# A fused adaLN transformer layer: the first norm's shift added late through bias terms, and K, Q of heads 0 and 1 taken by chunk groups as the scales come in

## The chip, the cores and the metric

One Trainium2 chip, 8 NeuronCores; the program runs on all of them. Core 2b+s takes batch entry b; of its 2048 tokens it computes the outputs of one half (its own eight blocks of 128, interleaved with those of its partner) and the keys and values of all. Nothing is exchanged. The metric is the device time in microseconds (us) of the slowest core.

## The reference, cut to what matters

```
mod = (silu(c) @ Wmod).reshape(B, 6, 1, 2048)          # sa, ca, ga, sb, cb, gb
h = layernorm(x) * (1 + ca) + sa                       # x: (4, 2048, 2048)
q, k, v = h @ Wq, h @ Wk, h @ Wv;  g = sigmoid(h @ Wg) # 16 heads of 128
q, k = rope(q), rope(k)
o = g_cmp*compressed + g_slc*selected blocks + g_swa*window   # three attentions
x = x + ga' * (o @ Wo)                                 # ga', gb': kept at 0.25 or more in size
h = layernorm(x) * (1 + cb) + sb
x = x + gb' * ((gelu(h @ W1) * (h @ W2)) @ W3)
```

Since h = hs + sa with hs = layernorm(x)*(1+ca), every product h @ W is hs @ W plus the row sa @ W, which is the same for all tokens. RoPE is linear, so a bias b on k becomes, after it, cos*b + sin*swap(b).

## The kernel before, in words

All large operands are bf16 in SBUF, channels in partitions: `hT` is [128, 16 chunks, 2048 tokens], own tokens first (token windows w = 0, 1 of 512), the others in w = 2, 3. Each engine has its own program written out in order; semaphores join them.

*Load and norm.* SP loads x in 16 steps k (4 windows of 4 chunk groups, 1 MB each) through a ring of three. VectorE casts a step into `hT` (`cast`, `xc_rdy`), ScalarE squares it (`square`, `sq_rdy`), TensorE sums both over channels by products with ones (`stats`, `st_ps`, banks 4 and 5). `moments` and `ln_mid` make mean and 1/std, `normalise` subtracts and multiplies, `modulate` scales and shifts chunk by chunk (`h_own` for w 0 and 1, `h_oth` for w 2 and 3).

*Modulation.* wmod comes in 24 slabs of 512 columns, [128, 16, 512], 4 MB in HBM and cast to bf16 on the way. The first eight are needed for the first norm: slabs 4 to 7 give ca (the scales), slabs 0 to 3 sa (the shifts). POOL loads them in 32 pieces through a ring of six (`wm0`); `gemv` multiplies a piece by the replicated silu(c); `mod_out` on VectorE folds the result to a column of `modv` (`mod_ev`). `MOD_ORDER` alternates scale and shift slabs. The other 16 are loaded one per attention stage (`mod_load`) and multiplied in its slot M.

*Windows.* A window is one projection output of 512 tokens of K or Q of one head (16 products of 128x512), or of 256 tokens of V of a head pair (32 of 128x256); there are 14 ahead of the attention (`UP_ORDER`), all of head 0 and pair 0, and up to 10 in each attention stage (`STAGE_WINS`). Windows alternate between banks 0 and 1, so window i waits for the evacuation of i-2 (`win_ev`). ScalarE evacuates (`evac`: three copies for K and Q, one for V), VectorE applies RoPE (`rope`) and takes block means of K (`kmean`).

*Attention.* Stage h is a list of slots on TensorE: W (window scores), S (scores by key block), C and T (the compressed scores and the block choice of head h+1), VC (block means of V), OT, and M. ScalarE takes exponentials, VectorE masks, selects and merges. `_plan` spreads a stage's windows evenly over its slots, so that the projections of head h+1 fill TensorE while head h's attention waits for the others. Before stage 0 come the slots VC, C, T of head 0.

*POOL's queue.* Its program is a single order of DMA issues: `kq_load` (ring of three for the wq and wk tiles), `mod_load(h+1)`, `v_load` (one buffer for wv), each behind a wait. What stands behind a wait there is issued late.

*After the attention* come the output projection, the second norm and the feed-forward part; nothing of these is touched.

## Time and profile before

| | us |
|---|---|
| median of 3 runs | 2500.79 (2500.76 to 2500.98) |
| the profiled execution, its own time | 2496.92 |
| its span on core 3, the slowest | 2495.4 (cores: 2488.9 to 2495.4) |
| TensorE busy | 2319.1 (93%) |
| VectorE, ScalarE, POOL busy | 1235.6, 633.9, 324.6 |
| granted TensorE clock, mean | 0.964 of full |
| HBM read, written | 396.97 MB, 41.94 MB |

Times in the rows are us from the start of the span on core 3, durations of one instruction in groups are ns. "Idle before" tells how long the engine stood before an instruction and who released it. A line of the timeline joins instructions of one kind that follow each other. The tiles of SBUF are views of one buffer, so they all carry the name ARENA; the line number tells them apart. L649 is `gemv`, L669 a K or Q window, L662 a V window, L764 the slot M, L699 the gate product, L794 the value products; on VectorE L1119 and L1123 are `normalise`, L1127 `modulate`, L1131 and L1134 `mod_out`, L1222 the first step of `select`; on ScalarE L950 is `square`, L978 to L980 `evac` of K and Q, L1001 the sigmoid; on POOL L535 is `mod_load`, L513 `v_load`, L561 and L571 the sums for the second norm.

### The profile page before, as it was taken

What the parts mean: (1) busy time and instruction counts of PE and PEld (TensorE: products, weight loads), DVE (VectorE), ACT (ScalarE), POOL (GpSimd) and SP (SyncE); (2) the same over time, 40 slices, a digit from 0 to 9 for tenths busy, and PEclk for the clock granted to TensorE, in tenths of its full rate; (3) what the DMA queues carried; (4) which work ended last, traced back from release to release, by engine and by line L of the source; (5) the groups of instructions that cost most, each with busy time, mean ns of one, the idle gap of its engine ahead of it and who ended that gap; (6) DMA issues with size and microseconds to landing.
All of it is one profiled execution on the core that took longest, in us unless ns stands there. A gap on an engine that the chain in (4) does not pass through costs nothing.

```text
span 2495.4 us, 38927 instructions; the slowest of 8 cores (2488.9 to 2495.4 us)
## 1 busy us (share of the span) xinstructions
PE 2319.1 (93%) x13476; PEld 1219.2 (49%) x13476; DVE 1235.6 (50%) x2577; ACT 633.9 (25%) x1015; POOL 324.6 (13%) x479
## 2 busy tenths in 40 slices
PE   4456999999999999989989999999999999999998
PEld 1114566666666666644434444444444444444443
DVE  2427444455544445452856642566326672267621
ACT  3004444455544444451131100111001110011100
POOL 1110100110000001016700012000110001100011
PEclk8568899999999999989989999999999999999999
DMA  9992434354543434477614689356893478843577
GB/s 221 160 189 85 77 52 69 52 84 69 87 69 52 69 52 74 68 148 203 131 37 77 106 133 168 59 99 101 137 154 61 92 120 139 139 76 72 98 117 120
DMA packets 70030, 256.69 MB, mean 103 GB/s; under 512 B 8400, under 2 KB 8912, under 8 KB 58576
## 3 DMA queue, kind: packets, MB, share of 16 engines
q0 software_dynamic: 58896, 218.33, 54.0%
q1 hardware_dynamic: 10944, 35.87, 4.3%
q8 instruction: 115, 1.88, 0.3%
q14 instruction: 75, 0.61, 0.1%
HBM read 396.97 MB, written 41.94 MB: 176 GB/s over the span
## 4 chain that ended last, share of the span: by engine, by line
PE 83%; DVE 7%; DMA 6%; issue 3%; ACT 1%; DVEq 0%; POOL 0%; SPq 0%; ACTq 0%; POOLq 0%
PE pb L891 27%; PE pb L925 18%; PE pb L669 13%; PE pb L662 8%; DMA ARENA<-wmod 3%; PE pb L727 3%; PE pb L837 3%; PE pb L794 2%; PE pb L729 2%; DMA ARENA<-xw 2%; PE pb L878 2%; PE pb L764 2%; DMA ARENA<-wu 1%; DVE ARENA L1119 1%; DVE ARENA L1353 1%
## 5 line engine op out<-in xcount | busy, mean ns | idle before, releaser
L891 PE MATMUL pb<-ARENA 128*128 128x512 bf16 x3360 | 726.4, 379 | 3.1 <-DVE ARENA L1363 1.9
L891 PEld LDWEIGHTS pb<-ARENA 128*128 128x128 bf16 x3360 | 328.3, 98 | 400.7 <-issue 10.1
L925 PE MATMUL pb<-ARENA 128*128 128x512 bf16 x2048 | 442.7, 379 | 0.0
L1436 DVE TENSOR_TENSOR ARENA<-pb,ARENA 128x512 f32<-128x512 f32 x420 | 286.3, 688 | 208.8 <-PE pb L891 208.1
L669 PE MATMUL pb<-ARENA 128*128 128x512 bf16 x1536 | 374.2, 384 | 10.0 <-DVE ARENA L1127 10.0
L925 PEld LDWEIGHTS pb<-ARENA 128*128 128x128 bf16 x2048 | 200.4, 98 | 241.6
L1011 ACT ACTIVATE ARENA<-pb 128x512 bf16<-128x512 f32 x352 | 210.2, 598 | 314.5 <-PE pb L729 265.9
L1490 DVE TENSOR_SCALAR ARENA<-pb,modv 128x512 f32<-128x512 f32 x128 | 94.1, 749 | 337.8 <-DMA outT<-ARENA 188.2
L662 PE MATMUL pb<-ARENA 128*128 128x256 bf16 x2048 | 249.3, 273 | 0.0
L669 PEld LDWEIGHTS pb<-ARENA 128*128 128x128 bf16 x1536 | 147.1, 99 | 167.3 <-issue 19.0
L662 PEld LDWEIGHTS pb<-ARENA 128*128 128x128 bf16 x2048 | 197.5, 98 | 42.2
L1081 ACT ACTIVATE ARENA<-pb 128x512 f32<-128x512 f32 x60 | 35.9, 598 | 678.7 <-PE pb L891 437.1
L1090 ACT ACTIVATE ARENA<-ARENA 128x512 bf16<-128x512 f32 x120 | 75.8, 632 | 259.7 <-DVE ARENA L1436 259.7
L535 POOL DMA_DIRECT2D ARENA<-wmod x128 | 67.6, 560 | 526.4 <-PE pb L764 526.3
L727 PE MATMUL pb<-ARENA 128*128 128x512 bf16 (+3 forms) x384 | 124.1, 332 | 7.2 <-DVEq L1135 5.5
L586 POOL DMA_DIRECT2D ARENA<-wu x64 | 34.2, 538 | 704.0 <-PE pb L891 619.0
L794 PE MATMUL pb<-ARENA 128*128 128x129 bf16 x1152 | 114.2, 223 | 1.6 <-DVE ARENA L1277 1.6
L729 PE MATMUL pb<-ARENA 128*128 128x512 bf16 (+3 forms) x384 | 115.3, 322 | 0.0
L837 PE MATMUL pb<-ARENA 128*128 128x512 bf16 x512 | 111.0, 379 | 1.3 <-ACT ARENA L1026 1.3
L649 PE MATMUL pb<-ARENA 128*128 128x512 bf16 x128 | 52.3, 563 | 61.2 <-DMA ARENA<-wmod 40.0
L794 PEld LDWEIGHTS pb<-ARENA 128*128 128x128 bf16 x1152 | 90.0, 99 | 39.0 <-issue 3.3
L978 ACT ACTIVATE ARENA<-pb 128x512 bf16<-128x512 f32 x96 | 57.3, 597 | 161.4 <-PE pb L669 159.7
(134 smaller groups left out, 2040.0 us busy)
## 6 DMA issues: line engine op xcount, KB each, us to landing
ARENA<-wu POOLq DMA_DIRECT2D x64, 1024.0 KB, 11.6
ARENA<-wmod POOLq DMA_DIRECT2D x128, 256.0 KB, 10.7
...
ARENA<-xw SPq DMA_DIRECT2D x16, 1024.0 KB, 15.0
...
```

The source lines that it names most:

```text
L662: mm = e.matmul(pjb(wi)[:, (u // 16) * 256:(u // 16) * 256 + 256], hT[:, dc, t * 128:(t + 1) * 128], wv_sb[:, dc, :], start=(dc == 0), sto ...
L669: mm = e.matmul(pjb(wi)[:], wqk_sb[:, (2 * h + (kind == "Q")) % 3, dc, :], hT[:, dc, w * 512:(w + 1) * 512], start=(dc == 0), stop=(dc == 15))
L727: mm = e.matmul(b[:, col:col + width], kr[:, hb, c * 128:(c + 1) * 128], qr[:, hb, j0 * 128:(j0 + nj) * 128], start=True, stop=False)
L729: mm = e.matmul(b[:, col + off:col + width], eexp[:, c * 128:(c + 1) * 128], T[:, hb, jm * 128:(j0 + nj) * 128], start=False, stop=True)
L794: mm = e.matmul(obk(j)[:, 0:129], pt[:, col + t * 128:col + t * 128 + 128], v_sb[:, vb, c, ho:ho + 129], start=False, stop=end)
L837: mm = e.matmul(pb[wob[i % 4]][:], wo_sb[:, dc, ec, :], oT[:, ec, hf * 512:(hf + 1) * 512], start=(ec == 0), stop=(ec == 15))
L891: mm = e.matmul(bank[:], lhs(k), rhs(k), start=(k == 0), stop=(k == 7))
L925: mm = e.matmul(bank[:], wl_sb[:, l % 4, hl, :], act[:, hl, hf * 512:(hf + 1) * 512], start=(hl == 0), stop=(hl == 15))
L1011: e.activation(P[:, s.e % NP_RING, :], b[:], AF.Exp, scale=KAPPA).then_inc(S["px"], 1)
L1090: e.activation(gel_sb[:, 4 * (p % 2) + k, :], cts[:, k, :], AF.Gelu_apprx_tanh).then_inc(S["ge"], 1)
L1436: e.tensor_tensor(out, pb[place(v, prod) % 8][:], other, ALU.add).then_inc(S["fv"], 1)
L1490: e.tensor_scalar(stage[:, l % 2, hf * 512:(hf + 1) * 512], pb[place_down(i) % 8][:], modv[:, 80 + dc:81 + dc], None, ALU.mult).then_inc(S ...
```

## The change

1. The scales come first (`MOD_ORDER`). The pieces are now 0.5 MB each in a ring of eight (`wm`, the one of the later slabs), `gemv` takes two products for each. SP may start on x steps 8 to 10 after 22 pieces (it was the sixth folded slab).
2. `h_own` means scaled only. After slab 3 of the scales the first six windows (K and Q of head 0 and K of head 1, own tokens) are taken in four groups of four chunks, into six banks at once (0, 1, 4 to 7), each group behind its chunks' scaling.
3. The order behind it is new. Windows V 0 to 3 and the gate product (bank 6) come before the statistics of steps 8 to 15; the other tokens are scaled by `rest`, a subtraction and one scalar_tensor_tensor a chunk.
4. The four shift slabs are loaded after x step 11 is cast and multiplied between the windows. Each is copied into `sarep`, and `bias` makes sa @ W for K, Q of heads 0 and 1, V of pair 0 and the gate, in bank 7 (312 columns).
5. `UP_ORDER` has 20 windows: all of head 1's K and Q too. Stage 0 keeps four V windows, which begin at its 14th slot (`el[13:]`). A fourth tile (`wqx`) holds wq of head 1.
6. The biases are put in afterwards: K and Q by two scalar_tensor_tensor each over the roped tensors (`fix(0)` before stage 0, `fix(1)` inside it), their block means after that; V by four additions on POOL (`v_fix`); the gate by an addition ahead of the sigmoid (`gpre`).
7. For the heads from 2 on, h itself gets the shift: once all 20 windows are through, VectorE adds it to chunks 0 to 5 (`hf_d`, in slots of stage 0) and POOL to chunks 6 to 15 (`hf_p`, ahead of its DMA issues of stage 0). Window 20 waits for both.

```diff
-UP_ORDER = [("K", 0, 0), ("K", 0, 1), ("Q", 0, 0), ("Q", 0, 1), ("V", 0, 0), ("V", 0, 1), ("V", 0, 2),
-            ("V", 0, 3), ("K", 0, 2), ("V", 0, 4), ("V", 0, 5), ("K", 0, 3), ("V", 0, 6), ("V", 0, 7)]
+UP_ORDER = [("K", 0, 0), ("K", 0, 1), ("Q", 0, 0), ("Q", 0, 1), ("K", 1, 0), ("K", 1, 1),
+            ("V", 0, 0), ("V", 0, 1), ("V", 0, 2), ("V", 0, 3),
+            ("K", 0, 2), ("V", 0, 4), ("V", 0, 5), ("K", 0, 3), ("V", 0, 6), ("V", 0, 7),
+            ("K", 1, 2), ("K", 1, 3), ("Q", 1, 0), ("Q", 1, 1)]
+NUP = len(UP_ORDER)
...
+            if h == 0:
+                el = el[13:]
...
-MOD_ORDER = [4, 0, 5, 1, 6, 2, 7, 3]
+MOD_ORDER = [4, 5, 6, 7, 0, 1, 2, 3]
...
-        return pb[wi % 2]
+        return pb[(0, 1, 4, 5, 6, 7)[wi]] if wi < 6 else pb[wi % 2]
+
+    def bank_turn(wi):
+        return wi - 1 if wi >= 8 else max(wi - 5, 0)
...
-                e.wait_ge(S["mod_ev"], 6)
+                e.wait_ge(S["m_part"], 22)
...
+            if 4 <= ld <= 6:
+                e.wait_ge(S["b_ps"], 1)
...
+        for k in range(4):
+            mod_load(k - 8)
+            if k < 3:
+                kq_load(k)
...
+        v_load(0)
+        kq_load(3)
+        e.wait_ge(S["xc_rdy"], 12)
+        for k in range(4, 8):
+            mod_load(k - 8)
...
+        bv = bsb[:, 8:264].rearrange("p (a n) -> p a n", a=2).unsqueeze(1).broadcast_to([128, 4, 2, 128])
+        e.wait_ge(S["bsb"], 1)
+        e.wait_ge(S["win_ev"], v_last(0) + 1)
+        for w in range(4):
+            t = v_sb[:, 0, 4 * w:4 * w + 4, :].rearrange("p t (a n) -> p t a n", a=2)[:, :, :, 0:128]
+            e.tensor_tensor(t, t, bv, ALU.add).then_inc(S["v_fix"], 1)
+        e.wait_ge(S["win_ps"], NUP)
+        e.wait_ge(S["g_ps"], 1)
+        e.wait_ge(S["mod_ev"], 8)
+        for dc in range(HPOOL, 16):
+            e.tensor_scalar(hT[:, dc, :], hT[:, dc, :], modv[:, dc:dc + 1], None, ALU.add
+                            ).then_inc(S["hf_p"], 1)
...
+                if h > 0:
+                    kq_load(2 * h + 3)
                 mod_load(h + 1)
             if h % 2 == 0 and h < 14:
                 v_load(h // 2 + 1)
...
+        def bias(cg):
+            e.wait_ge(S["sa_rdy"], cg + 1)
+            if cg == 0:
+                e.wait_ge(S["win_ev"], 6)
+                e.wait_ge(S["wqx_ld"], 16)
+                e.wait_ge(S["wg_ld"], 16)
+            bb = pb[7]
+            for dc in range(4 * cg, 4 * cg + 4):
+                for k, (kind, h) in enumerate((("K", 0), ("Q", 0), ("K", 1), ("Q", 1))):
+                    e.matmul(bb[:, 2 * k:2 * k + 2], kq_w(kind, h)[:, dc, :], sarep[:, dc, 0:2],
+                             start=(dc == 0 and k == 0), stop=False)
+                e.matmul(bb[:, 8:264], sarep[:, dc, :], wv_sb[:, dc, :], start=False, stop=False)
+                mm = e.matmul(bb[:, 264:312], sarep[:, dc, :], wg_sb[:, dc, :], start=False, stop=(dc == 15))
+            if cg == 3:
+                mm.then_inc(S["b_ps"], 1)
...
+                if bank_turn(wi) > 0:
+                    e.wait_ge(S["win_ev"], bank_turn(wi))
+                if wi == NUP:
+                    e.wait_ge(S["hf_d"], HPOOL)
+                    e.wait_ge(S["hf_p"], 16 - HPOOL)
...
+            gemv(2 * k)
+            gemv(2 * k + 1)
+        for i in range(16, 32):
             gemv(i)
-        e.wait_ge(S["h_own"], 16)
-        for wi in range(6):
+        for cg in range(4):
+            e.wait_ge(S["h_own"], 4 * cg + 4)
+            for wi in range(6):
+                for u in range(8 * cg, 8 * cg + 8, 2):
+                    proj(wi, u)
+        for wi in range(6, 10):
             window(wi)
-        for k in range(8, 12):
-            stats(k)
-        window(6)
-        window(7)
-        for k in range(12, 16):
-            stats(k)
         e.wait_ge(S["wg_ld"], 16)
+        e.wait_ge(S["win_ev"], 5)
         for j in range(8):
             for dc in range(16):
                 mm = e.matmul(pb[6][:, j * 48:(j + 1) * 48], hT[:, dc, j * 128:(j + 1) * 128],
                               wg_sb[:, dc, :], start=(dc == 0), stop=(dc == 15))
         mm.then_inc(S["g_ps"], 1)
+        e.wait_ge(S["win_ev"], 4)
+        for k in range(8, 12):
+            stats(k)
         e.wait_ge(S["h_oth"], 16)
-        for wi in range(8, 11):
+        for wi in range(10, 13):
             window(wi)
+        for k in range(12, 16):
+            stats(k)
+        for i in range(32, 40):
+            gemv(i)
         e.wait_ge(S["h_oth"], 32)
-        for wi in range(11, 14):
+        for wi in range(13, 16):
+            window(wi)
+            if wi == 14:
+                for i in range(40, 48):
+                    gemv(i)
+        for i in range(48, 56):
+            gemv(i)
+        bias(0)
+        bias(1)
+        for i in range(56, 64):
+            gemv(i)
+        window(16)
+        bias(2)
+        bias(3)
+        for wi in range(17, 20):
...
+                if p == 0:
+                    e.wait_ge(S["v_fix"], 4)
...
+        for wi in range(8):
             evac(wi)
         for k in range(8, 12):
             square(k)
-        evac(4)
-        evac(5)
+        evac(8)
+        evac(9)
         ln_mid(2)
-        for k in range(12, 16):
+        for k in range(12, 14):
             square(k)
-        evac(6)
-        evac(7)
+        for wi in range(10, 13):
+            evac(wi)
+        for k in range(14, 16):
+            square(k)
         ln_mid(3)
-        e.wait_ge(S["g_ps"], 1)
-        e.activation(gat[:], pb[6][:, 0:384], AF.Sigmoid).then_inc(S["g_rdy"], 1)
-        for wi in range(8, 14):
+        for wi in range(13, 17):
+            evac(wi)
+        e.wait_ge(S["bsb"], 1)
+        e.activation(bsw[0:64], bsb[64:128, 0:8], AF.Copy)
+        e.activation(bsw[64:128], bsb[0:64, 0:8], AF.Copy).then_inc(S["bsw"], 1)
+        e.wait_ge(S["g_pre"], 1)
+        e.activation(gat[:], gpre, AF.Sigmoid).then_inc(S["g_rdy"], 1)
+        for wi in range(17, 20):
...
+        def shift_first(m):
+            mod_first(m)
+            cg = m - 4
+            e.tensor_copy(sarep[:, 4 * cg:4 * cg + 4, :],
+                          modv[:, 4 * cg:4 * cg + 4].unsqueeze(2).broadcast_to([128, 4, 128])
+                          ).then_inc(S["sa_rdy"], 1)
...
+        for m in range(4):
+            mod_first(m)
+            ci(e.tensor_scalar(onepc[:, 4 * m:4 * m + 4], modv[:, 16 + 4 * m:20 + 4 * m], 1.0, None, ALU.add))
+            cw(e)
+            for dc in range(4 * m, 4 * m + 4):
+                t = hT[:, dc, 0:1024]
+                e.tensor_scalar(t, t, onepc[:, dc:dc + 1], None, ALU.mult).then_inc(S["h_own"], 1)
...
+        def rest(w):
+            e.wait_ge(S["rstd_rdy"], w + 1)
+            for cg in range(4):
+                t = hT[:, 4 * cg:4 * cg + 4, w * 512:(w + 1) * 512]
+                ci(e.tensor_tensor(t, t, mrep.unsqueeze(1).broadcast_to([128, 4, 512]), ALU.subtract))
+            for dc in range(16):
+                t = hT[:, dc, w * 512:(w + 1) * 512]
+                if dc % 4 == 0:
+                    cw(e)
+                e.scalar_tensor_tensor(t, t, onepc[:, dc:dc + 1], rstd, ALU.mult, ALU.mult
+                                       ).then_inc(S["h_oth"], 1)
...
+        for wi in range(6):
             rope(wi)
         for k in range(8, 12):
             cast(k)
         moments(2)
-        normalise(2)
-        cw(e)
-        for dc in range(16):
-            modulate(dc, 1024, 1536, "h_oth")
+        rest(2)
         for k in range(12, 16):
             cast(k)
+        e.wait_ge(S["h_oth"], 16)
         moments(3)
-        normalise(3)
-        cw(e)
-        for dc in range(16):
-            modulate(dc, 1536, 2048, "h_oth")
-        rope(8)
-        rope(11)
+        rest(3)
+        rope(10)
+        shift_first(4)
+        rope(13)
+        for m in range(5, 8):
+            shift_first(m)
+        rope(16)
+        e.wait_ge(S["b_ps"], 1)
+        e.wait_ge(S["sq_rdy"], 16)
+        e.tensor_copy(bsb, pb[7][:, 0:312]).then_inc(S["bsb"], 1)
+        e.wait_ge(S["bsb"], 1)
+        e.engine_nop().then_inc(S["ones_v"], 1)
+
+        def fix(h):
+            if h == 0:
+                e.wait_ge(S["bsw"], 1)
+            cw(e)
+            for dst, n, c in ((kr, NT, 4 * h), (qr, OT, 4 * h + 2)):
+                t = dst[:, h, :]
+                ci(e.scalar_tensor_tensor(t, cos_sb[:, 0:n], bsb[:, c:c + 1], t, ALU.mult, ALU.add))
+                cw(e)
+                ci(e.scalar_tensor_tensor(t, sin_sb[:, 0:n], bsw[:, c:c + 1], t, ALU.mult, ALU.add))
+                cw(e)
+            e.engine_nop().then_inc(S["kq_fix"], 1)
+            for w in range(4):
+                kmean(h, w)
+
+        fix(0)
+        e.wait_ge(S["g_ps"], 1)
+        e.tensor_tensor(gpre.rearrange("p (j n) -> p j n", n=48), pb[6][:, 0:384].rearrange("p (j n) -> p j n", n=48),
+                        bsb[:, 264:312].unsqueeze(1).broadcast_to([128, 8, 48]), ALU.add).then_inc(S["g_pre"], 1)
+        for wi in range(17, 20):
+            rope(wi)
...
-            for s in STAGES[h]:
+            for n, s in enumerate(STAGES[h]):
                 slot_dve(s)
+                if h == 0 and n == 12:
+                    fix(1)
+                if h == 0 and 4 <= n < 4 + HPOOL:
+                    if n == 4:
+                        e.wait_ge(S["win_ps"], NUP)
+                        e.memset(v_sb[:, 1].rearrange("p t (b n) -> p t b n", b=2)[:, :, :, 128:130], 1.0)
+                    dc = n - 4
+                    e.tensor_scalar(hT[:, dc, :], hT[:, dc, :], modv[:, dc:dc + 1], None, ALU.add
+                                    ).then_inc(S["hf_d"], 1)
                 for wi in todo:
                     rope(wi)
```

## Rows read from the trace of the kernel before

**Rows 1.** Busy time of each engine in stage 0: us, PE, PEld, DVE, ACT, POOL, clock, DMA, GB/s.

```profile
271.00:329.30 58.30, 58.29 (x436) 37.38 (x437) 24.77 (x77) 27.56 (x47) 5.83 (x11) 0.96 0.47 74
```

**Rows 2.** Timeline of TensorE, 84 to 171 us: start, length, line, operation, idle before.

```profile
85.92 8.29 PE L649 MATMUL pb<-ARENA 128*128 128x512 bf16 x24 [21.22 <-DVEq L1135]
...
95.51 1.02 PE L649 MATMUL pb<-ARENA 128*128 128x512 bf16 x4 [1.30 <-DMA ARENA<-wmod]
...
125.22 1.86 PE L649 MATMUL pb<-ARENA 128*128 128x512 bf16 x4 [1.56 <-DMA ARENA<-wmod]
...
170.79 15.46 PE L669 MATMUL pb<-ARENA 128*128 128x512 bf16 x64 [3.86 <-DVE ARENA L1127]
```

**Rows 3.** Timeline of VectorE, first fold of a slab, and the memsets.

```profile
84.17 0.68 DVE L1131 TENSOR_TENSOR ARENA<-pb,identf_sb 128x512 f32<-128x512 f32 x1
...
170.52 0.17 DVE L1189 MEMSET ARENA<- 128x128 bf16 x1
...
175.95 0.48 DVE L1195 MEMSET ARENA<- 128x512 bf16 x1 [0.15 <-issue]
```

**Rows 4.** Timeline of VectorE: moments, subtraction, the first select.

```profile
200.96 0.69 DVE L1107 TENSOR_SCALAR ARENA<-pb 128x512 bf16<-128x512 f32 x1 [2.14 <-PE pb L638]
...
204.94 4.63 DVE L1119 TENSOR_TENSOR ARENA<-ARENA 128x2048 bf16<-128x2048 bf16 x4 [1.70 <-ACT ARENA L959]
...
266.62 0.42 DVE L1222 TENSOR_TENSOR ARENA<-pb,ARENA 128x256 f32<-128x256 f32 x1 [5.71 <-PE pb L736]
```

**Rows 5.** Timeline of TensorE: gate products, window 11.

```profile
230.15 3.40 PE L699 MATMUL pb<-ARENA 128*128 128x48 bf16 x128
...
250.09 6.40 PE L669 MATMUL pb<-ARENA 128*128 128x512 bf16 x16 [6.09 <-DVE ARENA L1127]
```

**Rows 6.** Timeline of ScalarE: the sigmoid and the first activation of evacuation 8.

```profile
234.32 1.28 ACT L1001 ACT_TABLE_LOAD   x1
...
237.16 0.60 ACT L978 ACTIVATE ARENA<-pb 128x512 bf16<-128x512 f32 x1 [1.05 <-PE pb L669]
```

**Rows 7.** Groups by line and shape (SQUARE, VectorE, POOL): busy us, mean ns, idle before.

```profile
L950 ACT ACTIVATE ARENA<-ARENA 128x2048 bf16<-128x2048 f32 x16 | 30.2, 1907 | 49.0 <-DMA ARENA<-xw 29.1 <-PE pb L638 19.9
...
L1111 DVE SCALAR_TENSOR_TENSOR ARENA<-pb,ARENA 128x512 f32<-128x512 f32 x4 | 2.8, 692 | 0.4
...
L1258 DVE SCALAR_TENSOR_TENSOR ARENA<-pb,dsc,ARENA 128x128 f32<-128x128 f32 x128 | 44.9, 351 | 14.8 <-DVE ARENA L1256 1.8
...
L1358 DVE TENSOR_TENSOR ARENA<-ARENA 128x512 bf16<-128x512 bf16 x16 | 6.8, 425 | 2.0 <-DVE ARENA L1350 0.5
...
L1353 DVE TENSOR_TENSOR ARENA<-ARENA 128x512 bf16<-128x512 bf16 x16 | 18.2, 1139 | 1.7
...
L561 POOL TENSOR_TENSOR ARENA<-ARENA 128x512 f32<-128x512 f32 x30 | 41.0, 1366 | 33.5 <-DVE ARENA L1334 33.3
...
L571 POOL CAST ARENA<-ARENA 128x512 bf16<-128x512 f32 x2 | 1.2, 610 | 0.0
```

**Rows 8.** Timeline of TensorE in stage 0, up to the M of stage 1.

```profile
271.01 0.27 PE L716 MATMUL pb<-ARENA 128*128 128x128 bf16 x1 [1.15 <-DVE ARENA L1284]
...
276.59 3.62 PE L764 MATMUL pb<-ARENA 128*128 128x512 bf16 x16
...
305.69 0.60 PE L662 MATMUL pb<-ARENA 128*128 128x256 bf16 x4
...
324.06 1.69 PE L662 MATMUL pb<-ARENA 128*128 128x256 bf16 x14
...
329.31 3.62 PE L764 MATMUL pb<-ARENA 128*128 128x512 bf16 x16
```

**Rows 9.** POOL's timeline and DMA issues (KB, us to landing), 276 to 304 us.

```profile
277.73 4.22 POOL L535 DMA_DIRECT2D ARENA<-wmod  x8 [20.17 <-PE pb L764]
281.88 0.60 POOL L513 DMA_DIRECT2D ARENA<-wv  x1
...
ARENA<-wv POOLq DMA_DIRECT2D x1, 1024.0 KB, 20.9
```

113 lines of the change are left out of this document (48 added, 65 removed).

## The prediction

> **What bounds the kernel now.** I read three views in this order: the timeline of TensorE from the start, to find where it stands still; what it waits for there; and the busy time of each stretch, to see where a stall ends and steady work begins. The part that the change touches is the head, up to the second slot M (the projection of a modulation slab inside an attention stage), which starts at 276.6 us in stage 0 and at 329.3 us in stage 1 [rows 8]. Behind it nothing is changed, and TensorE is nearly always busy there: stage 0 already has 58.3 busy us in 58.3 [rows 1]. So a shift of the M of stage 1 is a shift of the end, and I forecast that one start.
>
> The head has two bounds. Up to 170.8 us it is the load of wmod: 32 pieces of 1 MB in HBM (4 MB a slab). From 95.5 to 125.2 us nine pieces follow each other, 29.7 us, or 3.3 us for each MB, with TensorE waiting for each [rows 2]. The first window of h starts at 170.8, released by VectorE's last scaling [rows 2]. From there to stage 0 (first scores at 271.0 [rows 8]) it is a chain through the two norms of the other half of h; TensorE stands 6.1 us before window 11, at 250.1 [rows 5].
>
> **A: the scales alone before the first windows.** Half of the 32 MB is off the front. Before 84 us nothing changes: x comes at its pace, the first piece of slab 2 waits for `mod_ev` 1 (TensorE stood 21.2 us for it [rows 2]), and that for VectorE, which reaches its first fold at 84.2 behind two normalisations [rows 3]. New in front of it are the memsets, 5.9 us (170.5 to 176.4) [rows 3], so the fold ends at 84.2+5.9+1.5 = 91.6. The eight pieces of slab 2 are in by then; those of slab 3 are issued from about 92.5 and are 4 MB. With them start, at 96.5 (`m_part` 22 in SP's queue, which was `mod_ev` 6), 3 MB of x. All 7 MB need 2+7x3.3 = 25 us, to 117.6, the pieces alone 15, to 107.7. The queues share, so I take 115 for the last piece, 116 for the first window: 55 us earlier.
>
> **B: six windows by chunk groups, then V 0 to 3.** The 96 matmuls need 0.24 us each at first (64 in 15.5 [rows 2]), so 22.4 us, to 138.4. The scaling of the last four chunks (about 4 us) hides behind the first three groups. Six evacuations of three 0.6 us activations [rows 6] keep ScalarE busy to 145. A V window is as many columns as the 16 products of M, 3.45 to 3.6 us [rows 8]: with 0.5 of waiting V 3 ends at 152.7, the gate products (3.4 [rows 5]) at 156.1. The squares of k=10 and 11 wait for `st_ps` 9 and 10, which now lie behind all that: statistics of k=8 to 157.8, two squares of 1.9 [rows 7] to 161.7, the last products to 163.1. As before, 4.1 us pass to the subtraction (moments at 201.0, subtraction at 204.9, less 0.1 [rows 4]) and 4.7 in it: 171.9. Then 16 scalar_tensor_tensor of 128x512. None of this form, all operands in SBUF, is in the trace: 692 ns with one in PSUM, 425 for a bf16 tensor_tensor [rows 7]. Next to each other each costs 0.08 less, so between 5.5 and 9.9 us; I take the slow end, since the nearest row by operation is that. The norm ends at 181.8, and TensorE has had nothing for 18.7 us; before, windows 6 and 7 lay there. The same again: K(0,2), V 4, V 5 (the first at low clock 6.4 instead of 3.45, as at 250.1 [rows 5]) to 195.3; statistics 12 to 15 with the squares of 14 and 15 behind three evacuations, to 202.2; slab 4's products to 205.8; second norm (4.1+4.7+9.9+about 0.2) to 221.1. TensorE stands 15 us.
>
> **C: the shift slabs come back.** K(0,3) and V 6 end at 231, slab 5's products at 234.4, V 7 at 237.9. POOL may issue the pieces of slab 6 only as those of slab 5 are consumed, from 231.4. From there 16 pieces of 0.5 MB are a pure transfer of 2+8x3.3 = 28.4 us: slab 7 is complete at 259.8. TensorE has only two biases (2 us) meanwhile, 20 us idle. K(1,2) at low clock, bias 2 and 3 (48 products of few columns; 128 of 48 columns are 3.4 us [rows 5]) end at 269. No row has a matmul of 2 columns: from the 0.027 us of a 48-column one to four times that, the four biases are 3 to 10 us, taken 4 as the nearest row is that one.
>
> **D: the correction, which now holds the last window.** The copy of the biases, two tiny activations, then `fix(0)`: two scalar_tensor_tensor of 2048 and two of 1024 columns. From 351 ns at 128 and 692 at 512 [rows 7] these are 2.06 and 1.15 us, 6.8 with waits; 3 if they went like a bf16 tensor_tensor of SBUF, and 16 if contention tripled them (below). Four means and the cast add 3.0, `gpre` 0.55. Behind `g_pre` in ScalarE's queue stand the sigmoid (table 1.28 [rows 6], itself 0.5) and then evacuation 17, and window 19 needs the bank of window 17: `win_ev` 18. With 3 us of contention: 270.3+9.8+3.0+0.7+1.9+1.8 = 287.5. TensorE has been done with window 18 since 276. Window 19 in low clock ends at 293.9. Evacuation, rope (3.1), select and T (266.6 to 271.0, 4.4 [rows 4, 8]) and two W slots without windows between them put the M of stage 0 at 302.4, before 276.6: 26 us late.
>
> On contention the rows speak against this change: the same tensor_tensor of 128x512 is 1139 ns in the half of the second norm that runs beside POOL's gathers and 425 in the other [rows 7]. `v_fix` (four POOL additions of 1024, 2x1.37 each, 11 us) falls on `fix(0)`, and POOL's ten additions on stage 0. The Trainium skill (GPSIMD Engine Reference, Specifications) says why: GpSimd's SBUF interfaces are shared with a VectorE instruction that has two SBUF inputs or runs in a two-port mode. It would have `fix(0)` slowed throughout, by up to 2.7 times, which makes the sum 8 us longer than with my 3.
>
> **E: stage 0, shorter in windows, held by POOL.** Six windows of 3.45 leave it, 20.7 us. But the V windows of head pair 1 need their weights, and in POOL's program these stand behind ten additions of 2048 columns which wait for `win_ps` 20, the end of window 19, and behind the eight issues of `mod_load(1)`. A one-input POOL row: cast 128x512 0.61 us [rows 7]; ten of 2048 in proportion, less some fixed part, are 21.5. Two-input additions, 1.37 us for 512 [rows 7], give 55: the upper end. Lower end 10 us, if bf16 went at twice the columns. In stage 0 before, the first piece is issued at 277.7, wv at 281.9, landing 20.9 later, 302.8: 25.1 us after the first issue [rows 9]. So 293.9+21.5+25.1 = 340.5. M ends at 306, and VectorE's added work there is some 15 us, so the slots ahead of the first V unit are over by 320 to 325 and TensorE waits 16 to 20 us. From V's start to its end 4 windows and 11 slots take 19.9 us (305.7 to 325.6), and 3.7 more pass to the M of stage 1 [rows 8]; 3 us of low clock come on top: 367.1. Before: 329.3. **Sum: 37.8 us later.** VectorE's six additions, `fix(1)` and the memset lie under the wait for wv; without that cover their 15 us would be on the path, since bare slots have no windows to fill them.
>
> The profiled execution took 2496.9 us (span 2495.4); with 37.8 it is 2534.7. The median of the runs is 2500.8, 3.9 above it: 2538.6, so 2539.
>
> The Trainium skill (GPSIMD Engine Reference, Elementwise — side-by-side cycle accounting) has short one-input bodies at 1.03 cycles of 1.2 GHz a column; by that alone ten additions would be an estimated 18 to 19 us, and the sum 3 us less; no row of before has such an addition.
>
> **Rivals.** (1) *The V weights are in time.* If POOL's additions are quick (1 us each) and the eight pieces do not delay wv, stage 0 is M 3.5, VectorE's 15.5, V's stretch 19.9 and 3.7, or 42.6 instead of 52.7: M of stage 1 at 345.0, 15.7 us late, 2516. For it: nothing but POOL's own order holds wv. Against: wv has had 25 us in every even stage [rows 9]. (2) *POOL's additions run at the two-input rate*, or are held by VectorE: 55 us for 21.5, TensorE waits 33 us more, 2572. For it: 1139 against 425 ns [rows 7]. Against: one tensor input only. (3) *The head is shorter than I sum it.* Place: the two norms and the slab chain. If the new VectorE form runs at the bf16 rate (4.4 us less in each norm, 4 in `fix(0)`), x doesn't hold slab 3 (7 us), no contention (3) and the clock rises at once (9), stage 0 begins 32 us sooner than I say, 6 before the old one; with (1) on top the time is 2485. It decides from where the gains in the head pass the 15.7 us that (1) leaves; alone, with wv late, they leave 2507. For it: 55 us won at the front are sure. Against: it needs five things at once. (4) *It doesn't do what it says*: the first windows wait for slab 3 until VectorE's scaling is done on all chunks, so that nothing overlaps; since gemv 16 to 31 stand ahead of the first group in TensorE's program this is nearly so already, and costs 3 us: inside my range.
>
> **How the numbers follow.** My forecast, with the sizes around it, 0.51; (1) 0.14; (2) 0.12; (3) 0.23, of which 0.17 ends faster by over 0.2% (5 us, about what can be told from no change), 0.04 within it and 0.02 slower. Faster 0.17, same 0.04, slower 0.79. The likeliest gives 2539, its own range 2520 to 2560. The whole range leaves out the faster side and what of (2) goes beyond its sum: 2502 to 2572.
>
> **What would show it.** First window of h at 116 (109 to 118); TensorE idle before K(0,2) and before V/K(0,3), 19 and 15 us, ended by VectorE; a run of products each ended by a wmod transfer from 231 to 260; window 19 held by an evacuation; the first V unit of stage 0 held by wv for 20 us, with POOL's additions at 2.15 us. It is wrong if stage 1's M starts before 329 us, if wv does not end TensorE's wait in stage 0, or if the stages behind differ in length from before.

## The result and the profile after

The changed kernel takes 2585.48 and 2586.92 us in the two of its runs that are compared, against 2500.8 us (median) for the kernel before on the same chip: 1.034 times the time before, 95% interval 1.031 to 1.037, or 85 us slower. The forecast was 2539, 38 us slower, range 2502 to 2572. The direction was right, the size was not, and the time lies above the range. The profiled execution is that of 2585.48 us, span 2583.9 on core 7. In some executions a die ran at a lower clock than the other; they are left out, and where a profiled one of an experiment was of that kind I compare distances between two instructions on a core of the other die.

The page of after, first lines:

```profile
span 2583.9 us, 39279 instructions; the slowest of 8 cores (2569.0 to 2583.9 us)
PE 2324.8 (90%) x13572; PEld 1222.6 (47%) x13572; DVE 1291.9 (50%) x2590; ACT 632.7 (24%) x1017; POOL 412.6 (16%) x525
```

TensorE is busy for 5.7 us more than before (2319.1), in a span 88.5 us longer, so the loss is waiting. The biggest jump is POOL's: 88 us more busy time (VectorE has 56 more). TensorE's timeline of after, its waits in the head and the two M slots (columns as in [rows 2]; a row at the edge of the stretch that was asked for counts only the instructions inside it). In after, L682 is `gemv`, L721 a K or Q window, L714 a V window, L841 the slot M, L848 and L871 products of the attention that wait for VectorE:

```profile
94.41 5.39 PE L682 MATMUL pb<-ARENA 128*128 128x512 bf16 x16 [25.51 <-DVEq L1219]
...
120.83 1.01 PE L682 MATMUL pb<-ARENA 128*128 128x512 bf16 x2 [4.65 <-DMA ARENA<-wmod]
...
125.65 14.65 PE L721 MATMUL pb<-ARENA 128*128 128x512 bf16 x60
...
192.73 5.72 PE L721 MATMUL pb<-ARENA 128*128 128x512 bf16 x16 [19.88 <-DVE ARENA L1295]
232.22 6.44 PE L721 MATMUL pb<-ARENA 128*128 128x512 bf16 x16 [16.42 <-DVE ARENA L1295]
...
274.66 1.01 PE L682 MATMUL pb<-ARENA 128*128 128x512 bf16 x2 [0.24 <-DMA ARENA<-wmod]
...
306.78 5.03 PE L721 MATMUL pb<-ARENA 128*128 128x512 bf16 x16 [17.18 <-ACT ARENA L1057]
...
351.28 0.59 PE L871 MATMUL pb<-ARENA 128*128 128x129 bf16 x4 [11.99 <-DVE ARENA L1403]
363.09 0.27 PE L848 MATMUL pb<-ARENA 128*128 128x129 bf16 x1 [10.03 <-DVE ARENA L1386]
...
395.69 2.29 PE L714 MATMUL pb<-ARENA 128*128 128x256 bf16 x10 [21.03 <-DMA ARENA<-wv]
...
420.61 3.62 PE L841 MATMUL pb<-ARENA 128*128 128x512 bf16 x16
```

The last row is the M of stage 1, which stood at 329.31 [rows 8]. It is 91.3 us late. The M of stage 2 follows 56.4 us behind it (477.03); before, that distance was 56.4 too (385.75 less 329.31). Over the eight cores the mean M of stage 1 moved by 89.7 us and the mean span by 87.5, so to about 2 us nothing is lost or won from there on, and the start I forecast was the right one to forecast. The M of stage 0 starts at 325.5 (276.6 before): 49 of the 91 us are lost in the head, 42 within stage 0. How full that stage is, from its M to the next (columns as in [rows 1]):

```profile
325.50:420.60 95.10, 42.76 (x332) 29.02 (x333) 54.79 (x71) 15.84 (x28) 49.59 (x19) 0.69 0.31 45
```

and before, from M to M:

```profile
276.60:329.30 52.70, 52.70 (x417) 34.79 (x416) 23.92 (x75) 26.36 (x45) 5.83 (x11) 1.00 0.52 81
```

TensorE had no gap there; now it is busy for 43 us of 95, at a granted clock of 0.69. VectorE is busy for 31 us more than before and POOL for 44. POOL's timeline of after shows what it does there (L565 is `v_fix`):

```profile
284.77 13.17 POOL L565 TENSOR_TENSOR ARENA<-ARENA 128x1024 bf16<-128x1024 bf16 x4 [8.03 <-DVE ARENA L1317]
312.11 57.13 POOL L570 TENSOR_SCALAR ARENA<-ARENA,modv 128x2048 bf16<-128x2048 bf16 x10 [14.17 <-PE pb L721]
369.21 4.30 POOL L546 DMA_DIRECT2D ARENA<-wmod  x8
373.43 0.60 POOL L539 DMA_DIRECT2D ARENA<-wv  x1
```

L570 are the ten shift additions: 5.71 us each, where I had put 2.15. The issue of wv (L539), which [rows 9] show at 281.88, comes at 373.43. And VectorE beside them, three kinds of its instructions in stage 0:

```profile
338.01 8.05 DVE L1431 TENSOR_SCALAR ARENA<-ARENA,modv 128x2048 bf16<-128x2048 bf16 x2
...
352.15 5.84 DVE L1431 TENSOR_SCALAR ARENA<-ARENA,modv 128x2048 bf16<-128x2048 bf16 x1
358.18 3.40 DVE L1379 TENSOR_TENSOR dsc<-dsc,gat 128x3 f32<-128x3 f32 x1
363.19 0.75 DVE L1431 TENSOR_SCALAR ARENA<-ARENA,modv 128x2048 bf16<-128x2048 bf16 x1
...
369.09 0.16 DVE L1379 TENSOR_TENSOR dsc<-dsc,gat 128x3 f32<-128x3 f32 x1
```

The same addition takes 0.75 us or 5.84, and a product of three columns 3.40 us while POOL adds and 0.16 at 369.1, as POOL's last addition ends. TensorE's waits of 12.0 and 10.0 us stand behind such instructions. So there are three suspects for stage 0, all of them POOL's additions: they hold POOL's queue (wv late), they hold VectorE, and the first V window of stage 0 waits for them by its own semaphore (`hf_p`; they end 43.8 us behind M). In the head there are three: x and wq/wk beside the last slab of scales, ScalarE's order (window 19 waits 17.2 us for an evacuation), and POOL's `v_fix` beside `fix(0)`.

### The profile page after: what moved, and what is told of

The parts are those of the page before. It is cut to its first block, busy times and chain, and to the rows that moved or that the text cites. A ratio compares the mean times of both kernels' runs of the same rounds, so it can differ in the third digit from the quotient of the medians.

```text
span 2583.9 us, 39279 instructions; the slowest of 8 cores (2569.0 to 2583.9 us)
## 1 busy us (share of the span) xinstructions
PE 2324.8 (90%) x13572; PEld 1222.6 (47%) x13572; DVE 1291.9 (50%) x2590; ACT 632.7 (24%) x1017; POOL 412.6 (16%) x525
## 4 chain that ended last, share of the span: by engine, by line
PE 81%; DVE 7%; DMA 5%; issue 4%; ACT 2%; POOL 1%; DVEq 0%; ACTq 0%; POOLq 0%; SPq 0%
PE pb L970 27%; PE pb L1004 17%; PE pb L721 12%; PE pb L714 8%; DMA ARENA<-wmod 3%; PE pb L916 2%; PE pb L800 2%; PE pb L871 2%; PE pb L802 2%; PE pb L957 2%; PE pb L841 2%; DMA ARENA<-wv 1%; DVE ARENA L1295 1%; DVE ARENA L1488 1%; DVE ARENA L1485 1%
## 5 line engine op out<-in xcount | busy, mean ns | idle before, releaser
L970 PEld LDWEIGHTS pb<-ARENA 128*128 128x128 bf16 x3360 | 328.0, 98 | 401.3 <-issue 10.7
L721 PE MATMUL pb<-ARENA 128*128 128x512 bf16 x1536 | 375.5, 386 | 53.5 <-DVE ARENA L1295 36.3
L714 PE MATMUL pb<-ARENA 128*128 128x256 bf16 x2048 | 250.6, 273 | 21.5 <-DMA ARENA<-wv 21.0
L721 PEld LDWEIGHTS pb<-ARENA 128*128 128x128 bf16 x1536 | 148.1, 99 | 215.7 <-issue 68.6
L714 PEld LDWEIGHTS pb<-ARENA 128*128 128x128 bf16 x2048 | 197.8, 98 | 65.1 <-issue 22.8
L546 POOL DMA_DIRECT2D ARENA<-wmod x192 | 102.8, 560 | 748.1 <-PE pb L841 515.0
L871 PE MATMUL pb<-ARENA 128*128 128x129 bf16 x1152 | 114.6, 223 | 16.0 <-DVE ARENA L1403 13.5
L871 PEld LDWEIGHTS pb<-ARENA 128*128 128x128 bf16 x1152 | 90.1, 100 | 54.0 <-issue 20.4
L916 PE MATMUL pb<-ARENA 128*128 128x512 bf16 x512 | 111.0, 379 | 1.3 <-ACT ARENA L1110 1.3
L682 PE MATMUL pb<-ARENA 128*128 128x512 bf16 x128 | 45.3, 482 | 72.9 <-DMA ARENA<-wmod 47.4
## 6 DMA issues: line engine op xcount, KB each, us to landing
ARENA<-wl POOLq DMA_DIRECT2D x64, 512.0 KB, 13.5
ARENA<-wq POOLq DMA_DIRECT2D x16, 512.0 KB, 11.6
```

Of the source, the lines that this page charges most:

```text
L546: e.dma_start(out=wm[:, i % 8], in_=wmod[MOD_ORDER[8 + k] if k < 0 else 8 + k, :, 2 * part:2 * part + 2, :]).then_inc(S[f"wm_{i % 8}"], 16)
L714: mm = e.matmul(pjb(wi)[:, (u // 16) * 256:(u // 16) * 256 + 256], hT[:, dc, t * 128:(t + 1) * 128], wv_sb[:, dc, :], start=(dc == 0), sto ...
L721: mm = e.matmul(pjb(wi)[:], kq_w(kind, h)[:, dc, :], hT[:, dc, w * 512:(w + 1) * 512], start=(dc == 0), stop=(dc == 15))
L871: mm = e.matmul(obk(j)[:, 0:129], pt[:, col + t * 128:col + t * 128 + 128], v_sb[:, vb, c, ho:ho + 129], start=False, stop=end)
L916: mm = e.matmul(pb[wob[i % 4]][:], wo_sb[:, dc, ec, :], oT[:, ec, hf * 512:(hf + 1) * 512], start=(ec == 0), stop=(ec == 15))
L970: mm = e.matmul(bank[:], lhs(k), rhs(k), start=(k == 0), stop=(k == 7))
```

## The experiments

In what follows "first window" is the start of the first window of h, M0 and M1 the M slots of stages 0 and 1. In after, on core 7, the first window stands at 125.65, M0 199.8 us behind it, M1 295.0. These vary from core to core: over the eight cores of after the first window starts at 122.0 to 127.2, M1 286.4 to 297.4 us behind it (mean 292.8), and from M0 to M1 it is 90.1 to 95.3 us (mean 93.3). So where one core is compared with another, some us are scatter, and I give the range over the cores beside it. Experiments 1 to 4 ran on one chip, 5 to 8 on a second, 9 and 10 on a third, each with the kernel before beside them; the change itself was not run again beside them.

**1. The additions on VectorE** (`e1_dve_adds`)

```
-HPOOL = 6
+HPOOL = 16
 # VectorE, stage 0:
-                if h == 0 and 4 <= n < 4 + HPOOL:
-                    dc = n - 4
+                if h == 0 and 4 <= n < 12:
+                    for dc in (2 * n - 8, 2 * n - 7):
 # POOL: the loop of ten tensor_scalar removed; TensorE: window 20's wait for hf_p removed
```

> Changed kernel with all sixteen shift additions of stage 0 on VectorE (two per slot, slots 4 to 11), none on POOL. POOL then issues the stage-0 pieces of wmod right behind the products of M (about 327 to 331 us) and wv lands about 353 instead of 395.7 us: I expect 2585.5 - 42 = 2543 us (2533 to 2553), and VectorE's small operations of stage 0 back at their usual 0.16 to 0.4 us. Rival: stage 0 is bound by VectorE anyway, ten more additions fill what POOL's absence frees, and less than 15 us is won (over 2570).

**2. V weights first** (`e2_v_first`): `v_load(1)` moved ahead of POOL's additions.

```
             e.tensor_tensor(t, t, bv, ALU.add).then_inc(S["v_fix"], 1)
+        v_load(1)
...
-            if h % 2 == 0 and h < 14:
+            if h % 2 == 0 and 0 < h < 14:
                 v_load(h // 2 + 1)
```

> Changed kernel with only the load of wv for pair 1 issued ahead of POOL's ten additions; these stay on POOL. If the load behind the additions is a cost of its own, the first V window of stage 0 starts at the end of the additions, about 369 us instead of 395.7: 2585.5 - 26 = 2559 us (2553 to 2566). Rival: the additions alone set the start and the load is covered; then no change (2583 or more).

**3. Both** (`e3_both`): the edits of 1 and 2 together.

> Both: additions on VectorE and wv ahead of everything. Nothing of POOL's is then late in stage 0 and only VectorE's work (sixteen additions of 0.8 us, fix(1) of 10 us, merges) can hold it: stage 1's M at about 370 instead of 420.6 us, 2535 us (2525 to 2545). Rival (VectorE is the bound of stage 0): within 3 us of the run with the additions on VectorE alone.

Profiled: 2540.65 us (1; expected 2543), 2588.24 (2; expected 2559; four cores at a granted clock of 0.956 to 0.958 end at 2548 to 2558, the four at 0.945 to 0.947 at 2583 to 2587), 2564.40 (3; expected 2535; four cores at 0.960 to 0.963 end at 2528 to 2537, the others, at 0.951 and 0.952, at 2559 to 2563). Ratios to before: 1.014 (0.993 to 1.035), 1.028 (1.023 to 1.032) and 1.019 (1.015 to 1.024). The cores' clocks differ and the intervals are wide, so the distances decide:

| | core | first window | M0 | M1 | M0 to M1 | first window to M1 |
|---|---|---|---|---|---|---|
| after | 7 | 125.65 | 325.47 | 420.61 | 95.1 | 295.0 |
| 1, on VectorE | 1 | 126.48 | 320.90 | 376.58 | 55.7 | 250.1 |
| 2, V weights first | 1 | 120.36 | 313.55 | 386.83 | 73.3 | 266.5 |
| 3, both | 7 | 121.03 | 311.30 | 367.55 | 56.3 | 246.5 |

From M0 to M1 the cores agree well: 55.2 to 56.4 us in the first kernel, 72.6 to 73.3 in the second, 55.5 to 56.4 in the third. From the first window to M1 the first kernel is 45 us shorter than after (44 by the means of eight cores). The second is 28.5 shorter by this core, which is the earliest of its eight; by the four cores at the higher clock (266.5 to 272.8) it is 23. With the weights early and the additions still on POOL, stage 0 takes 73.3 us, and no transfer ends a wait of TensorE in it; VectorE does. TensorE's waits in the second kernel, its first V window, and POOL's additions:

```profile
339.48 0.59 PE L872 MATMUL pb<-ARENA 128*128 128x129 bf16 x4 [15.35 <-DVE ARENA L1404]
351.29 0.27 PE L849 MATMUL pb<-ARENA 128*128 128x129 bf16 x1 [10.04 <-DVE ARENA L1387]
357.25 0.27 PE L849 MATMUL pb<-ARENA 128*128 128x129 bf16 x1 [4.62 <-DVE ARENA L1387]
...
362.67 1.80 PE L715 MATMUL pb<-ARENA 128*128 128x256 bf16 x10
...
300.19 57.26 POOL L571 TENSOR_SCALAR ARENA<-ARENA,modv 128x2048 bf16<-128x2048 bf16 x10 [14.82 <-PE pb L722]
```

Without additions on POOL these waits are 3.03, 2.46 and 2.05 us (the third kernel). In the first kernel, VectorE's sixteen cost this:

```profile
330.29 2.74 DVE L1424 TENSOR_SCALAR ARENA<-ARENA,modv 128x2048 bf16<-128x2048 bf16 x4
```

0.68 us each, eleven for all sixteen, where POOL took 57 for ten. And the third shows nothing over the first in stage 0 (56.3 and 55.7): once POOL is free, wv is not late. Of the 39.4 us between after and the first kernel (M0 to M1), 21.8 go when wv is early, and the other 17.6 only when the additions leave POOL (20.4 and 17.1 by the means of eight cores). So the late weights had covered a second cost of the additions.

What makes up the 17.6 is not separated by these runs. In the second kernel the additions end at 357.45, 43.9 us behind M0, and the first V window, which may not start before that (`hf_p`), starts at 362.67, 49.1 behind M0; in the third it starts at 337.71, 26.4 behind M0. VectorE's waits ended last, but with VectorE free V would have come at most 5.2 us sooner: the other 17.5 of the 22.7 us would have stood by the wait for the additions alone. A kernel with the additions on POOL and without that wait in the way was not run.

**4. The front** (`e4_front`): x steps 8 to 10, wv and the fourth wq/wk tile wait until all 32 scale pieces are used.

```
-                e.wait_ge(S["m_part"], 22)
+                e.wait_ge(S["m_part"], 32)
...
+        e.wait_ge(S["m_part"], 32)
         v_load(0)
         kq_load(3)
```

> Changed kernel in which x steps 8 to 10, wv of pair 0 and wq of head 1 are issued only after slab 3's last piece is consumed (6 MB taken out of the transfer that the first window waits for). My theory: the first window of h starts at about 111 instead of 125.7 us, and the rest moves with it as far as the late loads allow: 2585.5 - 12 = 2574 us (2569 to 2580). Rival: the 6 MB only come back as a wait before V 0 (which needs wv about 22 us later) and before the statistics of x step 11, and less than 4 us is won.

Measured: 2571.66, 2571.71 and 2597.95 us (expected 2574), ratio 1.025 (1.011 to 1.039). On core 3 the first window is at 112.06 and M1 at 406.35, 294.3 us behind it: what is won at the front passes through, and no wait comes back for it. The eight cores have the first window at 111.0 to 113.4, 12.4 us sooner than after by the mean. From slab 2's first product to the first window it is 18.9 to 20.1 us, for 28.3 to 31.4 in after, 11 us less by the mean: that is the transfer of slab 3, which is now used at the pace at which it comes. The start of slab 2's products (92.81 here) scatters by 2 to 5 us from core to core in each of these kernels.

```profile
92.81 6.71 PE L683 MATMUL pb<-ARENA 128*128 128x512 bf16 x18 [27.35 <-DVEq L1220]
...
111.25 1.01 PE L683 MATMUL pb<-ARENA 128*128 128x512 bf16 x2 [0.28 <-DMA ARENA<-wmod]
112.06 2.34 PE L722 MATMUL pb<-ARENA 128*128 128x512 bf16 x5
```

**5. ScalarE's order** (`e5_act_order`)

```
+        evac(17)
+        evac(18)
         e.wait_ge(S["g_pre"], 1)
         e.activation(gat[:], gpre, AF.Sigmoid).then_inc(S["g_rdy"], 1)
-        for wi in range(17, 20):
-            evac(wi)
+        evac(19)
```

> Changed kernel with evacuations 17 and 18 ahead of the wait for g_pre and the sigmoid on ScalarE, nothing else. If that order holds window 19, its 17 us of idle time ahead of window 19 go, POOL's additions start 14 to 16 us earlier, and the end moves by as much: stage 1's M some 15 us earlier in the distance from the first window of h, about 2571 us. Rival: the correction on VectorE holds stage 0 anyway (C waits for the means of K, which are done at 302 us) and less than 5 us is won.

Measured: 2566.1, 2567.1 and 2569.2 us (expected 2571), ratio 1.029 (1.027 to 1.031). TensorE on core 3:

```profile
296.06 3.62 PE L827 MATMUL pb<-ARENA,banda_sb 128*128 128x260 bf16 x16 [5.03 <-POOL ARENA L565]
302.70 0.38 PE L811 MATMUL pb<-kcmp,ARENA 128*128 128x32 bf16 x8 [3.02 <-DVE kcmp L1249]
317.39 1.01 PE L819 MATMUL pb<-ident_sb,ARENA 128*128 128x128 bf16 x8 [14.31 <-DVE ARENA L1358]
```

The wait ahead of window 19 is gone, and VC waits for `v_fix` instead (5.03). M0 comes only 4.1 us sooner (195.7 us behind the first window), because POOL's additions, which now start at 295.90, fall on the select (14.31 us of waiting for its last step). M1 comes 16.6 us sooner, 278.3 behind the first window (16.5 by the means of eight cores). So the order did cost what was said, but by way of POOL: POOL's additions wait for the end of window 19.

**6. `v_fix` on VectorE, behind `gpre`** (`e7_vfix_dve`): the four additions of 128x1024 moved from POOL's program to VectorE's.

> Changed kernel with the four additions of V's bias moved from POOL to VectorE, behind gpre. If their running together stretched fix(0), its four instructions fall from 3.7, 4.0, 2.9, 2.9 us to about 2.34 and 1.28 us each, as in fix(1), 6.2 us less in all, and window 19 starts 6 us sooner after the biases. Rival: the form has that price by itself the first time; then they stay within 1 us.

Measured: 2576.65 us in the one run that is compared. VectorE in after (`fix(0)`):

```profile
285.25 3.72 DVE L1327 SCALAR_TENSOR_TENSOR ARENA<-ARENA 128x2048 bf16<-128x2048 bf16 x1 [0.69 <-ACT ARENA L1083]
289.08 3.96 DVE L1329 SCALAR_TENSOR_TENSOR ARENA<-ARENA 128x2048 bf16<-128x2048 bf16 x1
293.14 2.89 DVE L1327 SCALAR_TENSOR_TENSOR ARENA<-ARENA 128x1024 bf16<-128x1024 bf16 x1
296.13 2.89 DVE L1329 SCALAR_TENSOR_TENSOR ARENA<-ARENA 128x1024 bf16<-128x1024 bf16 x1
```

and in this kernel (core 6), with POOL silent:

```profile
280.83 2.35 DVE L1321 SCALAR_TENSOR_TENSOR ARENA<-ARENA 128x2048 bf16<-128x2048 bf16 x1 [0.69 <-ACT ARENA L1077]
283.29 2.35 DVE L1323 SCALAR_TENSOR_TENSOR ARENA<-ARENA 128x2048 bf16<-128x2048 bf16 x1
285.75 1.28 DVE L1321 SCALAR_TENSOR_TENSOR ARENA<-ARENA 128x1024 bf16<-128x1024 bf16 x1
287.14 1.28 DVE L1323 SCALAR_TENSOR_TENSOR ARENA<-ARENA 128x1024 bf16<-128x1024 bf16 x1
...
292.36 4.62 DVE L1338 TENSOR_TENSOR ARENA<-ARENA 128x1024 bf16<-128x1024 bf16 x4
```

`fix(0)` takes 7.6 us instead of 13.8, as expected, and `v_fix` 4.6 us on VectorE where POOL needed 13.2. TensorE waits 11.0 us for window 19 instead of 17.2. M1 comes 6.1 us sooner (288.9 behind the first window; 6.9 by the means of eight cores).

**7. One addition of POOL where nothing needs it** (`e6_pool_alone`): a single extra `tensor_scalar` of 2048 columns on POOL, ahead of `v_fix`, its result unused.

> Changed kernel with one more POOL addition of 2048 columns (h chunk 0 plus a column, into unused space) at about 277 us, where VectorE stands idle for 5 us. It measures the price of POOL's addition alone. If 5.7 us each in stage 0 is contention with VectorE, it takes 2 to 2.6 us here; if it is the instruction's own price, 5.3 to 5.7 us.

POOL, and then VectorE's copy of a shift slab (`sarep`), which it happens to meet:

```profile
273.41 5.46 POOL L561 TENSOR_SCALAR ARENA<-ARENA,modv 128x2048 bf16<-128x2048 bf16 x1
...
261.24 0.43 DVE L1269 CAST ARENA<-modv 128x512 bf16<-128x512 f32 x1
274.00 5.16 DVE L1269 CAST ARENA<-modv 128x512 bf16<-128x512 f32 x1
```

The kernel takes 2580.53 us in its one run, and stands in for the change on the chip of 5 to 8 (M1 291.5 us behind the first window by the mean of its cores): kernel 5 is 13 us under it and kernel 6 is 4. POOL needs 5.46 us for a single addition, 5.71 each in stage 0 beside VectorE's work: the price is the instruction's own. The reverse is plain: the same copy takes 0.43 us at 261.2 and 5.16 at 274.0, ending at 279.2, just behind POOL's end at 278.9. The Trainium skill (SBUF — State Buffer, SBUF: two separate sides) says that of a VectorE instruction that needs the shared ports and a GpSimd one, whichever starts first has them for its whole length and the other is blocked; this row agrees. The rows of `fix(0)` do not: its first instruction starts at 285.25, 0.5 us behind the first of POOL's four (284.77, 3.3 each), and is through after 3.72 us, where waiting out POOL's other 2.8 and then taking its own 2.35 would be 5.2, if POOL's recorded lengths are taken as they stand. What passes between the two there stays open. By the pace that another page names for one-input bodies (the Trainium skill, GPSIMD Engine Reference, Elementwise — side-by-side cycle accounting: 1.03 cycles of 1.2 GHz a column) the instruction would be an estimated 1.8 us; the measured 5.46 us is three times that, and decides.

**8. All of it together, rearranged** (`b1_best`). No addition on POOL (ten on VectorE, six on ScalarE as Identity with bias), `v_load(1)` early, the front of 4, the order of 5, `v_fix` on VectorE; the ropes of windows 18 and 19 behind the select; V windows from the 10th slot of stage 0; and the shift slabs loaded right after the first seven windows, so that their products fill TensorE's waits for the two norms:

```
 # POOL
-        e.wait_ge(S["xc_rdy"], 12)
+        e.wait_ge(S["win_ps"], 7)
         for k in range(4, 8):
             mod_load(k - 8)
 # TensorE
         for k in range(8, 12):
             stats(k)
+        for i in range(32, 48):
+            gemv(i)
         e.wait_ge(S["h_oth"], 16)
...
         for k in range(12, 16):
             stats(k)
+        for i in range(48, 64):
+            gemv(i)
         e.wait_ge(S["h_oth"], 32)
         for wi in range(13, 16):
             window(wi)
+        for cg in range(4):
+            bias(cg)
+        for wi in range(16, 20):
+            window(wi)
 # ScalarE, stage 0, slots 3 to 8
+                    e.activation(hT[:, dc, :], hT[:, dc, :], AF.Identity, bias=modv[:, dc:dc + 1])
```

> The change with its costs taken out one by one: loads of x 8 to 10, wv and wq of head 1 behind slab 3; the products of shift slabs 0, 1 inside the first norm's stall and of slabs 2, 3 inside the second's; all biases behind window 15, so that windows 16 to 19 cover the correction; V's correction on VectorE; evacuations 17 to 19 ahead of the sigmoid; the sixteen shift additions on VectorE (10) and ScalarE (6), none on POOL; wv of pair 1 first in POOL's queue; V windows from the 10th slot. My theory (the idea is sound, its placing cost the time): stage 0's M at about 258 us, stage 1's at about 300 instead of 329.3 before: ratio about 0.988, 2471 us beside a before of 2501. Rival (the work added to VectorE, some 35 us of corrections and additions, is the cost, wherever it is put): stage 1's M at 325 or later, ratio 0.998 or more.

Measured: 2483.05 us median of 5 (2481.67 to 2484.86) against 2495.3 us for the kernel before on that chip; ratio 0.9953, interval 0.9939 to 0.9967. It is faster than both: 12 us, or 0.5%, under the one before, and 97 under the change (2580.53 for the kernel of 7 on the same chip; by the ratios, 97 too). Expected was 0.988, so only some 40% of the gain came. TensorE on core 3:

```profile
112.29 2.89 PE L711 MATMUL pb<-ARENA 128*128 128x512 bf16 x10
...
182.61 4.86 PE L711 MATMUL pb<-ARENA 128*128 128x512 bf16 x16
...
221.24 5.99 PE L711 MATMUL pb<-ARENA 128*128 128x512 bf16 x16 [0.94 <-DVE ARENA L1284]
...
259.81 0.38 PE L793 MATMUL pb<-kcmp,ARENA 128*128 128x32 bf16 x8 [6.25 <-DVE kcmp L1237]
...
266.47 5.56 PE L823 MATMUL pb<-ARENA 128*128 128x512 bf16 x16 [0.52 <-ACT ARENA L1077]
...
317.67 2.54 PE L823 MATMUL pb<-ARENA 128*128 128x512 bf16 x11
```

The waits of 19.9 and 16.4 us ahead of K(0,2) and K(0,3) are filled with the products of the shift slabs, but these in turn wait for their transfers: 12 us ahead of K(0,2), which starts 70.3 us behind the first window, 3.2 later than in after. M0 is 10 us earlier than before (276.59 [rows 8]). It was expected at 258: VectorE, with `v_fix` and `fix(0)` in a row, is 6.25 us late for C, so here the rival's bound shows, though its time (0.998 or more) did not come. M1 is 11.6 us earlier than before, 18 later than expected.

**9. All sixteen additions on VectorE** (`b2_dve_adds`)

> The rearranged version once more, with all sixteen shift additions of stage 0 on VectorE instead of ten there and six on ScalarE. Theory (ScalarE's six additions of 2.0 us sit between exponentials that TensorE waits for: the rearranged version showed six waits of 1.4 to 1.7 us ended by the exponentials between 277 and 287 us): stage 0, 51.2 us long there, gets shorter by 5 to 8 us less what VectorE's six additions of 0.68 us (4.1 us) cost, so the M of stage 1 starts 2 to 6 us sooner and the time is 2477 to 2481 against 2483. Rival (VectorE, 36 busy us of 50 in the head of stage 0, is the bound there): 0 to 4 us slower, 2483 to 2487.

**10. And the V windows late** (`b3_late_v`): `el = el[13:]` again.

> As the version before it, but the four V windows of stage 0 begin at the 14th slot, as in the change, instead of the 10th. Theory (the slots at the front of stage 0 are short of filling work, so windows begun early lie under the waits for exponentials; the weights are in time now): 1 to 3 us slower than the version with the early start. Rival (windows early only delay the scores that ScalarE waits for): no difference or up to 2 us faster.

Measured: 2481.3 to 2482.8 us in three runs and 2509.85 in a fourth (9); 2483.1 to 2486.4 in five and 2508.66 and 2514.43 in two more (10). The longer ones have a pair of cores at 0.957 to 0.961. Ratios to before 0.989 (0.979 to 0.999) and 0.993 (0.986 to 0.999). From M0 to M1 on cores 0 to 3: 51.2, 50.6, 49.9 and 51.2 us in 8; 50.9, 51.1, 51.0 and 51.6 in 9; 53.7, 53.3, 54.1 and 53.4 in 10. My theory for 9, that six ScalarE additions of 2.0 us held the exponentials, fell: with them gone stage 0 is no shorter, and TensorE waits for VectorE instead, as its rival said (9, core 3):

```profile
278.98 0.59 PE L852 MATMUL pb<-ARENA 128*128 128x129 bf16 x4 [4.35 <-DVE ARENA L1390]
283.95 1.86 PE L703 MATMUL pb<-ARENA 128*128 128x256 bf16 x8 [3.53 <-DVE ARENA L1420]
```

In 8 VectorE had 6.8 us of additions and ScalarE 12.1 beside it; in 9 VectorE has all sixteen, 10.9 us. Starting the V windows four slots sooner is worth 2.5 us (9 against 10), as expected.

## Why the prediction was right in direction and wrong in size

M1 was forecast at 367.1 and came at 420.6, 53.5 us later. By the steps:

**A, the front: 9.7 us short.** First window at 125.65 for 116, outside the 109 to 118 I gave, as on every core (122.0 to 127.2). Two sizes: the first fold ended 2.5 us late (94.1 for 91.6; x step 7 was cast at 61.62, where before it was 58.91), and from there to the first window it took 31.5 us for my 24.4. I had counted 7 MB, and left out wv and the fourth wq/wk tile, 3 MB which POOL issues right behind the scale pieces. Experiment 4 keeps all six MB of x and weights away from slab 3, and the stretch up to the first window is 11 us shorter.

**B, the norms: right.** TensorE stood 19.9 and 16.4 us for 18.7 and 15, released by VectorE as said. The form that [rows 7] didn't have, scalar_tensor_tensor of 512 columns in SBUF, took 0.67 us from one to the next, 10.7 us a norm: just above my slow end of 9.9, which I had taken.

**C, the shift slabs: mechanism right, 6 us short.** Slab 7 was complete 149.8 us behind the first window for 143.8. TensorE's waits there were ended piece by piece by the transfer, as said. K(0,3) was 1.5 us late already (106.6 for 105.1 behind the first window), the first issue of slab 6 2.1 (117.5 for 115.4), and the transfer took 32.3 us for 28.4; why it did was not tested. The four biases took 4.8 us for my 4 (2.9 and 1.9).

**D, the correction: right in kind.** Window 19 was held by an evacuation behind the sigmoid, 17.2 us for the 11.5 between 276 and 287.5; relative to slab 7 it started 3.6 us later than forecast and took 1.4 less. `fix(0)` took 13.8 us for 6.8 and 3 of contention, the high bound being 16: here the contention was put too small. With POOL silent it takes 7.6 (experiment 6), so 6.2 of the 13.8 are POOL's, a slowing by 1.8; the factor of up to 2.7 (1139 against 425 ns [rows 7]) that the prediction set beside it was too much. M0 was lost further by the select (8.0 us of waiting, 3.8 without POOL's additions): forecast 8.5 us behind the end of window 19, it came at 13.7. That did not count for the end, since POOL's queue did.

**E, stage 0: the step that failed.** "A one-input POOL row: cast 128x512 0.61 us [rows 7]; ten of 2048 in proportion, less some fixed part, are 21.5." They took 57.1, 35.6 us more and two thirds of the whole miss. The row was of the same engine, size and number of inputs, but of another operation; the ends I gave were 10 and 55, and the truth lay above the upper one. The sentence beside the sum that would have taken 3 us off it pointed further away still (experiment 7). All that follows in the chain held: eight issues and wv 26.5 us behind the last addition for 25.1, V to M1 24.9 for 26.6. (9.7 of A, 6.0 of C, 3.6 less 1.4 of D, 0.3 at POOL's start, 35.6, 1.4 and less 1.7 make the 53.5.)

**The rivals.** (2), additions at the two-input rate, came nearest, and I gave it 0.12 (its other half, additions held by VectorE, did not hold: 5.46 us with VectorE out of the way): 5.71 us is four times 1.43, and [rows 7] had 1.37 for 512 columns. What I held against it, one tensor input only, didn't matter. Its 2572 falls 13.5 us short of the time, with the 18 us of A, C and D missing. (The time missed by 46.5 us where M1 missed by 53.5: the span grew by 2.8 less than M1 moved, and the forecast had added 3.9 for the median of before lying above its profiled run.) (1) and (3) fell: wv was issued 92 us later than before, and of the five gains of (3) four didn't come; the clock rose a little sooner than I had it (window 19 5.0 us for 6.4). (4) cost nothing: the first window follows the last product of slab 3 at once, and its 96 products take 22.4 us without a gap, as forecast. And one thing no case had: I said that VectorE's added work lies under the wait for wv. It did, but that work had grown. Experiment 2 takes the cover away, and 17.6 us stand there: VectorE held by POOL, and behind it the window's own wait for the additions. A forecast that moved wv alone would have missed them.

The range was too narrow at the top for one reason: with POOL's price open between 10 and 55 us I placed the range's top at the sum with 55, with nothing for the other steps being off in the same direction.
